# Taking the last two tiles of each turn half by half, and evicting the last half in two parts

**Trace summary.** How to read it: one execution, slowest core, us unless ns; L and a number is a source line. 1 busy time by engine, 2 the same in 40 slices (tenths; PEclk the granted TensorE clock), 3 DMA queues, 4 the chain that set the end, 5 groups by cost and what they waited for, 6 DMA issues and landing times.

```text
span 99.9 us, 1482 instructions
## 1 busy us (share of the span) xinstructions
PE 95.7 (96%) x416; PEld 71.8 (72%) x416; DVE 70.6 (71%) x179; ACT 78.7 (79%) x119; POOL 0.2 (0%) x4
## 2 busy tenths in 40 slices
PE   5999999999999999999999999999999999999971
PEld 1348886777777777777777778888888888777830
DVE  1147767887777777887777779778678778778741
ACT  5158878988888888898888889989889889989920
POOL 0000000000000000000000000000000000000000
PEclk9999999999999999999999999999999999999998
DMA  2999999999999999999999999999999999998000
GB/s 42 406 439 428 410 432 421 417 424 428 424 421 424 417 428 424 424 428 417 417 424 428 421 416 423 416 418 413 418 421 416 418 416 418 418 418 355 1 3 7
DMA packets 5770, 37.81 MB, mean 379 GB/s; under 512 B 772, under 2 KB 776, under 8 KB 3336
## 3 DMA queue, kind: packets, MB, share of 16 engines
q1 hardware_dynamic: 5768, 37.79, 91.6%
HBM read 37.79 MB, written 0.00 MB: 378 GB/s over the span
## 4 chain that ended last, share of the span: by engine, by line
PE 90%; DMA 5%; DVE 1%; ACT 1%; issue 0%; SPq 0%; ACTq 0%
PE h_ps L212 89%; DMA landing<-xw 5%; PE h_ps L223 1%; ACT h L352 1%; DVE x_r L267 0%; SPq L150 0%; PE y_ps L230 0%; DVE h L313 0%; DVE y L317 0%; ACTq L351 0%
## 5 line engine op out<-in xcount | busy, mean ns | idle before, releaser
L212 PE MATMUL h_ps<-x_r,w_lo 128*128 128x512 f32 x192 | 75.9, 395 | 0.2 <-DVE x_r L267 0.2
L212 PE MATMUL h_ps<-x_r,w_hi 128*128 128x512 f32 x192 | 75.3, 392 | 0.0
L267 DVE CAST x_r<-landing 128x512 fp32r<-128x512 f32 x96 | 37.4, 423 | 18.9 <-DMA landing<-xw 11.8
L337 ACT ACTIVATE low_copy<-landing 128x1536 bf16<-128x1536 uint16 (+1 forms) x38 | 48.1, 1265 | 0.0
L212 PEld LDWEIGHTS h_ps<-x_r,w_lo 128*128 128x128 f32 x192 | 36.1, 188 | 14.6 <-DVE x_r L267 4.5
L212 PEld LDWEIGHTS h_ps<-x_r,w_hi 128*128 128x128 f32 x192 | 36.2, 189 | 5.6
L335 ACT ACTIVATE w_hi<-landing 128x768 fp32r<-128x768 f32 (+1 forms) x38 | 28.4, 747 | 14.1 <-DMA landing<-xw 10.9
L270 DVE TENSOR_TENSOR w_lo<-landing,w_hi 128x256 fp32r<-128x256 f32 x76 | 35.8, 491 | 2.4
L337 ACT ACTIVATION_READ_ACCUMULATOR low_copy<-landing x38 | 7.1, 187 | 0.0
L203 PE MATMUL h_ps<-zeros 128*128 128x512 bf16 x10 | 4.5, 634 | 0.0
L203 PEld LDWEIGHTS h_ps<-zeros 128*128 128x128 bf16 x10 | 1.5, 152 | 2.7 <-issue 2.7
(11 more groups left out here) (13 smaller groups left out, 2.1 us busy)
## 6 DMA issues: line engine op xcount, KB each, us to landing
landing<-xw SPq DMA_DIRECT2D x19, 1152.0 KB, 5.6
landing<-late_xw SPq DMA_DIRECT2D x17, 768.0 KB, 6.2
landing<-xw SPq DMA_DIRECT2D x1, 896.0 KB, 4.9
landing<-late_xw SPq DMA_DIRECT2D x1, 640.0 KB, 6.4
landing<-xw SPq DMA_DIRECT2D x1, 384.0 KB, 3.3
held<-consts SPq DMA_DIRECT2D x1, 36.0 KB, 6.2
out<-y SPq DMA_DIRECT2D x1, 2.0 KB
```

Source lines behind the costliest of these rows:

```text
L212: last = nc.tensor.matmul(h1_ps[:, m, :], w[:, at + m * P:at + (m + 1) * P], x, start=False, stop=False, skip_group_check=True)
L267: return nc.vector.tensor_copy(x_of(x_r, e), raw_x(e))
L337: nc.scalar.activation(x_of(low_copy, e, n), low, ACT.Copy, accum_out=low_sums[:, bass.ds(column, 1)]).then_inc(x_checked, n)
```

**Starting point.**

| What | Value |
|---|---|
| median of 3 runs | 101.73 us (101.66 to 101.79) |
| time of the profiled execution | 101.7 us, of which the span of the profile is 99.9 |
| TensorE (PE) busy | 95.7 us, 96% of the span; granted clock 0.997 |
| chain that ended last | PE L212 (matmuls of the first layer) 89% of the span, DMA landing 5% |
| VectorE (DVE) and ScalarE (ACT) busy | 70.6 us (71%) and 78.7 us (79%) |
| one first-layer matmul (L212), as recorded | 392 to 395 ns, overlapping the next |
| DVE cast of x, 512 columns | 423 ns |
| DVE subtraction for w_lo, 256 columns (x76, two forms) | 491 ns mean |
| DMA | 37.79 MB read, packets in flight 91.6% of 16 engines' span |
| load of three tiles, issue to landing | 5.6 us (median of 19), 1152 KB |
| load of two tiles, issue to landing | 6.2 us (median of 17), 768 KB |

**Reference program.**

```python
# x (512, 12288), W1 (256, 12288), W2 (32, 256), Wout (1, 32)
h1 = relu(x @ W1.T + b1)
h2 = relu(h1 @ W2.T + b2)
out = h2 @ Wout.T + bout
```

**Modification.** TensorE takes tiles 0 to 9 of each turn as before. Of tiles 10 and 11 it takes first the first half of H1 for both and then the last half for both. In the three-tile turns VectorE orders the work on the last slot so that tile 11 is ready before its own weights' rest (which the next tile uses) is made. VectorE evicts the last half of h1 in two instructions, of 384 and of 128 columns, and the second layer waits for the first before block 0 and for the second before block 3.

```diff
+CUT = 384
...
+            def add_tile(e, m):
+                at = (e - LEAD) % RING * H1 + m * P
+                for w in (w_lo, w_hi):
+                    last = nc.tensor.matmul(h1_ps[:, m, :], w[:, at:at + P], x_r[:, e * NB:(e + 1) * NB],
+                                            start=False, stop=False, skip_group_check=True)
+                return last
+
             def multiply(r, e):
                 pe.wait_ge(tiles_ready, r * RING + (e + 1))
...
                 for m in range(halves):
...
+                    add_tile(e, m).then_inc(tiles_summed[m], 1)
+
+            def multiply_two(r, e):
+
+                for t in (e, e + 1):
+                    pe.wait_ge(tiles_ready, r * RING + (t + 1))
+                    add_tile(t, 0).then_inc(tiles_summed[0], 1)
+                for m in range(1, halves):
+                    for t in (e, e + 1):
+                        add_tile(t, m).then_inc(tiles_summed[m], 1)
...
                 for m in range(halves):
-                    pe.wait_ge(h1_ready[m], n)
                     for j in range(blocks):
+                        if j == 0:
+                            pe.wait_ge(h1_ready[m], 2 * n - 1 if m == halves - 1 else n)
+                        if m == halves - 1 and j == CUT // P:
+                            pe.wait_ge(h1_ready[m], 2 * n)
...
-                for e in range(RING):
+                for e in range(RING - 2):
                     multiply(r, e)
+                multiply_two(r, RING - 2)
...
                 rest_of_w(e, 1).then_inc(tiles_ready, 1)
-                round_x(e + 2)
-                rest_of_w(e + 1, 2).then_inc(tiles_ready, 1)
+                if s < slots - 1:
+                    round_x(e + 2)
+                    rest_of_w(e + 1, 2).then_inc(tiles_ready, 1)
+                else:
+
+                    rest_of_w(e + 1, 1)
+                    round_x(e + 2).then_inc(tiles_ready, 1)
+                    rest_of_w(e + 2, 1)
...
-                nc.vector.tensor_scalar(h1[:, m, :], h1_ps[:, m, :], b1_sb[:, m:m + 1], 0.0,
-                                        ALU.add, ALU.max).then_inc(h1_ready[m], 1)
+                for part in (slice(0, CUT), slice(CUT, NB)):
+                    nc.vector.tensor_scalar(h1[:, m, part], h1_ps[:, m, part], b1_sb[:, m:m + 1], 0.0,
+                                            ALU.add, ALU.max).then_inc(h1_ready[m], 1)
```

More of the change, by code:

```diff
@@ L204, in add_nothing @@
                                      skip_group_check=True)
+            def add_tile(e, m):
[4 more added lines that the diff above has]
+                return last
             def multiply(r, e):
                 pe.wait_ge(tiles_ready, r * RING + (e + 1))
-                x = x_r[:, e * NB:(e + 1) * NB]
-                at = (e - LEAD) % RING * H1
                 for m in range(halves):
[L211 to L214, removed]
+                    add_tile(e, m).then_inc(tiles_summed[m], 1)
[6 more added lines that the diff above has]
+                        add_tile(t, m).then_inc(tiles_summed[m], 1)
             def sum_flag():
```

**Estimate beforehand.** The prediction took PE and the transfers to be in balance, with a short chain after the last matmul setting the end. It summed 101.73 + 0.12 + 0.06 = 101.91 us, and forecast 101.95, range 101.65 to 102.5.

**After the run.** The changed kernel took 107.07 us as a median of 5 executions (104.85 to 108.04), beside 101.79 us before (101.66 to 106.9, 5 executions). The time scatters, and so, more rarely, does that of the kernel before: of the 45 executions of it that were timed beside the kernels of this study, 14 took more than 103 us. That scatter is part of the cause.

What follows compares the result with a forecast made beforehand.

Steps and rivals of the forecast that it cites:

- PE's stall: Three-tile turns: tile 11 wanted two matmuls sooner, PE stalls about 0.2 us, paid once; 0.12 us in the sum.
- the tail: After the last first-layer matmul: two evictions end 0.13 us later, the shorter last block returns 0.05 to 0.09; net 0.06.
- Balance of PE and the transfers: In the turns: twelve gapless matmuls take 2.78 us, the period at which three-tile groups land; PE has almost no stock.
- The later refill: One load per turn issued 0.46 us later; landing takes 5.6 us, another load is queued ahead, so zero cost.
- 0.21 us from the end of a cast to the first matmul: Tile 11 in the turns: flag and weight load, 46.02 - 45.81, taken as the source of PE stalling about 0.2 us.

**Why the prediction was wrong.**

The change made the kernel 3.75% slower, 107.07 us in the median, where 101.95 us with a range of 101.65 to 102.5 was forecast. The main cause is the moment at which one refill is issued, not PE's work. The change delays one refill in each three-tile turn; the DMA engines, which have no slack against PE, run dry, come back out of step, and PE stands still for data. In the trace the delayed load was issued at 18.23 us in place of 17.57, the transfers fell from 424 to 249 GB/s a microsecond later, and PE, idle for all of 24 to 25 us, was 3.7 us behind by 44 us, 4.5 at the end. A delay alone (0.44 us, by an altered wait, all else as in the kernel before) took that kernel to 108.34 us (105.05 to 109.05), beside 101.69. And with the three-tile refills cut by 22% of their bytes, so that the transfers had slack, the change cost 0.34 us (101.21 against 100.87).

The prediction had slower as the likeliest outcome (0.47), but from PE's stall and the tail. These are small, so the direction came out right by luck.

Step by step:

1. **Balance of PE and the transfers.** The prediction read that PE has almost no stock and that both have a period of 2.78 us. That was right, and it is the reason why a disturbance of the transfers goes through to PE. The consequence was not drawn.
2. **PE's stall on tile 11.** It was put at 0.2 us, paid once, 0.12 in the sum. In the changed kernel's trace it was 0.15 us in each of the first four turns and 0.11 in the fifth, probably because the waits for landings in between let PE run close behind its data again. With the transfers relieved it was paid once, as forecast (0.10 us in the first turn, none in the next four), but the two-tile turns, which the sum left out, had one of 0.24 us at tiles 10 and 11 of the seventh turn. All of it comes, with the tail, to 0.34 us. This step held but for size. Its 0.21 us from the end of a cast to the first matmul was misread: the first of the two casts begins at 45.43 and lasts 0.42, so it ends at 45.85, and the matmul at 46.02 came at its regular distance behind the one before. In the stall itself the weight load followed the end of the cast by 0.05 us (16.80 to 16.85).
3. **The later refill.** This is the step that failed. The prediction said that another load is ahead in the queue, and put zero on a delay of 0.46 us. The delay was 0.66 us, as PE's stall adds to it. The prediction judged the reserve by the 5.6 us from issue to landing. What was left of it is the time from the issue to the moment at which the *first* of the sixteen engines is through with the load ahead: 1.56 to 1.77 us before and 0.98 us after, and engines idled. The term was worth several us, and it does not simply add 0.46: engines start again at different times, a load has landed only with the last of them (22.49 to 24.68 us for the first to the last, where it had been 22.02 to 22.67), so the next refills are late in turn. The time to the first engine's end is no limit by itself, though: with the loads cut by 22% it was 0.84 to 1.01 us and nothing was lost, and in the change with nearly all refills early it was 1.9 us or more, and the engines parted at 35.8 us all the same.
4. **The tail.** A net 0.06 us was forecast. The evictions took 0.88 us, as estimated, and the tail 0.07 more. Alone in the kernel before, this part gave 101.91 us beside 101.69, a ratio of 1.0012 with an interval of 0.9989 to 1.0036.

The Trainium skill, "DMA: Bandwidth & Descriptors", section "Why a DMA increments its semaphore by 16 and not by 1", says that the engines of one DMA finish independently and that only the full count means that all data landed. The trace agrees: the last of the sixteen 4-byte packets came at 24.68 us and the cast waiting for that load began at 25.06.

What is not settled: a late refill is enough for the loss, but it is not the only way to it. The change with that refill nearly back in its old place (0.23 us late) still took 104.20 us (101.88 to 109.21), and an early refill brings the loss too. The change with that refill issued early (16.89 us) took 108.21 us, the kernel before with it early 107.29, and with nearly all refills early 106.18 us; the change with nearly all of them early took 105.07. And the kernel before itself took over 103 us in 14 of 45 executions. So its usual 101.7 us rests on a rhythm of issues and engines that each shift tried here, by 0.2 to 0.7 us, tended to break. What first throws one engine behind when the issue is early is open. An equal share of the loss to each of the five turns is not shown either: the refill at 43.97 us was late too, the rate fell to 268 GB/s, and PE lost nothing there. Fifteen engines were through with the load ahead by 45.04 us, some of them idle for a while, and one worked on it until 46.00; the next landing came 2.79 us behind that load's, at the usual distance.

**What to carry to other kernels.**

Where transfers and an engine run in balance, find what each refill waits for before moving any instruction that counts for it, and read the time from the issue to the first engine's end of the load ahead beside the time to landing. Cost a shifted refill, late or early, in such a kernel as a risk of several per cent and not as zero, even if another load is in the queue. If a reordering must move a refill, give the stream slack first: fewer bytes made the same reordering cost 0.34 us in place of 5.

**What the runs showed of the hardware.**

- A stream of 1152 KB loads keeps all 16 DMA engines busy at 424 GB/s with the next load issued 1.56 us ahead of the first engine's end. With 0.98 and 1.26 us engines idled in the traces, and with 1.38 and 1.43 us two or three of the engines did, until 20.7 us or later. With three-tile loads of 896 KB in place of 1152, 0.84 to 1.01 us cost nothing: the sixteen engines ended each load 0.3 to 0.6 us apart.
- When the queue was nearly dry (two engines in use, each beginning a packet every 0.35 us), a load whose issue ran from 29.59 to 29.92 us had its first packets at 30.54: 0.95 us from the start of the issue, 0.62 from its end. The kernel's first load is alike: issue from 0.74 to 1.16, first packets at 1.78. The Trainium skill, "DMA: Bandwidth & Descriptors", section "Specifications", gives a first-byte latency of about 0.6 us for this path; the trace agrees when it is counted from the end of the issue.
- In a disturbed stream single packets of 9216 bytes take long: 0.92 us in the changed kernel at 19.6 us and 1.42 at 26.4, and up to 1.89 in the execution of 105.64 us of the kernel with only the tail altered. In the even stream 0.347 us is usual, and between 12 and 58 us the longest was 0.61.
- After PE had stood still from 24.2 to 26.2 us, the granted clock was 0.50 (1.2 GHz) for 3.4 us, and the matmuls were 0.43 us apart in place of 0.23, in that same execution of 105.64 us.
- Order can be lost and found again. In the changed kernel sixteen engines that ended 1.4 us apart on one load (44.56 to 46.00) ended 0.46 apart on the next, and the next three loads followed at 2.76 us each.
